# A recommender's three-layer network with the pairs of row tiles shifted by one tile

**Profile.** One profiled execution on the slowest core, in us unless ns is written; L12 is line 12 of the kernel. 1 busy time (PEld: TensorE's weight loads), 2 busy tenths in 40 slices (PEclk: granted clock), 3 DMA queues, 4 the chain that ended last, 5 costly groups with the idle time before them and its releaser, 6 DMA issues.

```text
span 57.0 us, 1169 instructions
## 1 busy us (share of the span) xinstructions
PE 51.8 (91%) x404; PEld 48.4 (85%) x404; DVE 33.7 (59%) x113; ACT 29.2 (51%) x65; POOL 34.9 (61%) x43
## 2 busy tenths in 40 slices
PE   1999479979999999999999999999999999999930
PEld 1784258869999999999999999999999999899720
DVE  4356863632694269546934891599169736944760
ACT  0099826569556627490938193648506360543500
POOL 6167777776777777777776777777777600001600
PEclk9999999999999999999999999999999999999996
DMA  0175304000000010000000000000000000000000
GB/s 0 16 233 175 62 15 128 20 15 16 8 15 10 15 26 13 11 13 20 10 10 13 19 10 16 11 17 16 17 11 10 16 12 11 0 0 0 0 0 6
DMA packets 2974, 1.45 MB, mean 25 GB/s; under 512 B 1747, under 2 KB 2846, under 8 KB 2969
## 3 DMA queue, kind: packets, MB, share of 16 engines
q0 software_dynamic: 1536, 0.66, 5.7%
q10 hardware_dynamic: 690, 0.53, 3.1%
q1 hardware_dynamic: 742, 0.19, 1.4%
HBM read 4.91 MB, written 0.01 MB: 86 GB/s over the span
## 4 chain that ended last, share of the span: by engine, by line
PE 80%; DMA 8%; issue 4%; DVE 2%; ACT 1%; POOL 0%; DVEq 0%
PE h1p L463 13%; PE h1p L469 12%; PE h1p L464 12%; PE tp L438 11%; PE hT_bank L480 5%; PE h_bank L506 5%; DMA x<-L_rec_item_emb,row_ids 5%; PE h_bank L495 3%; DMA ids<-r_user 3%; PE h_bank L492 3%; PE h_bank L491 3%; PE h1p L449 3%; PE h1p L450 2%; PE h1p L455 1%; PE h_bank L530 1%
## 5 line engine op out<-in xcount | busy, mean ns | idle before, releaser
L181 POOL DMA_INDIRECT x<-L_rec_item_emb,row_ids x16 | 16.4, 1028 | 4.9 <-issue 4.9
L181 POOL DMA_INDIRECT x<-L_rec_user_emb,row_ids x15 | 15.0, 998 | 4.6 <-issue 4.6
L212 ACT ACTIVATE xT_hi<-tp 128x512 fp32r<-128x512 f32 x14 | 8.4, 598 | 15.8 <-PE tp L438 15.8
L463 PE MATMUL h1p<-w_hi,xT_hi 128*128 128x260 f32 x56 | 15.5, 304 | 0.0
L289 DVE TENSOR_TENSOR xT_lo<-tp,xT_hi 128x512 fp32r<-128x512 f32 x14 | 9.6, 685 | 9.1 <-ACT xT_hi L212 9.1
L464 PE MATMUL h1p<-w_lo,xT_hi 128*128 128x260 f32 x56 | 14.4, 283 | 0.0
L464 PEld LDWEIGHTS h1p<-w_lo,xT_hi 128*128 128x128 f32 x56 | 10.6, 190 | 0.0
L463 PEld LDWEIGHTS h1p<-w_hi,xT_hi 128*128 128x128 f32 x56 | 10.6, 189 | 0.0
L469 PE MATMUL h1p<-w_hi,xT_lo 128*128 128x260 f32 x56 | 10.1, 302 | 0.0
L208 ACT ACTIVATE x<-end_rows 128x512 f32<-128x512 f32 x14 | 8.8, 627 | 0.0
L438 PE MATMUL tp<-ident,x 128*128 128x128 f32 x56 | 8.4, 272 | 0.0
(11 more groups left out here) (105 smaller groups left out, 75.4 us busy)
## 6 DMA issues: line engine op xcount, KB each, us to landing
w<-L_rec_dW ACTq DMA_DIRECT2D x2, 256.0 KB, 3.1
x<-L_rec_user_emb,row_ids POOLq DMA_INDIRECT x16, 2.5
x<-L_rec_item_emb,row_ids POOLq DMA_INDIRECT x16, 2.4
w<-L_rec_dW SPq DMA_DIRECT2D x1, 128.0 KB, 2.1
vec_rows<-L_rec_cw SPq DMA_DIRECT2D x2, 2.0 KB
w<-L_rec_dW SPq DMA_DIRECT2D x1, 32.0 KB, 1.9
ids<-r_item ACTq DMA_DIRECT2D x1, 8.0 KB, 1.9
ids<-r_user SPq DMA_DIRECT2D x1, 8.0 KB, 1.8
```

Of the source, the lines that this page charges most:

```text
L181: pool.indirect_dma_start(out=x[:, t, table, :], out_offset=None, in_=TABLES[table], in_offset=bass.IndirectOffsetOnAxis(ap=row_ids[:, tab ...
L212: nc.scalar.activation(xT_hi[:, t, :, :], tp[t % 2][:, :], ACT.Copy).then_inc(hi_ready, 1)
L463: mm(h1p[t % 2][:, 0:W], xT_hi[:, t, c, :], w1_hi[:, c, :], start=(c == 0), stop=False)
```

**Timings so far.**

- time, median of 3 runs (range): 58.65 us (58.49 to 59.15)
- profiled execution: its time, its span, granted clock: 58.86 us, 57.0 us, 0.992
- PE busy, 0 to 7.26 us: 5.17 of 7.26 us
- PE busy, 7.26 to 14.40 us (tiles 0 and 1): 6.44 of 7.14 us
- PE busy, 14.40 to 51.84 us (layer 1 of tiles 2 to 15): 37.44 of 37.44 us
- PE busy, 51.84 to 57.00 us (tail): 2.76 of 5.16 us
- VectorE, ACT, POOL busy over the span: 33.7, 29.2, 34.9 us
- one operation of `split_h1`: high part, low part: 479 ns, 474 ns (14 of each)
- gather of tile 3's item rows: issue starts; median from issue to landing: 13.12 us; 2.4 us
- weights for the transposes of tile 3 begin to load: 15.55 us

**Task.**

```python
ue, ie = user_emb[user], item_emb[item]          # 2048 rows of 256 from each table
x0 = jnp.concatenate([ue, ie], axis=-1)          # 2048 x 512
x1 = x0 * (x0 @ cw1)[:, None] + x0
x2 = x0 * (x1 @ cw2)[:, None] + x1
h = relu(x0 @ dW1 + db1)                         # 512 -> 256
h = relu(h @ dW2 + db2)                          # 256 -> 128
h = relu(h @ dW3 + db3)                          # 128 -> 64
out = jnp.concatenate([x2, h], axis=-1) @ Wo + bo
```

**Change tried.** Tile 0 goes alone through layers 2 and 3, and the pairs are now tiles 1 and 2, 3 and 4, up to 13 and 14, with tile 15 alone at the end. For tiles 0 and 15 h1 is kept unsplit. On the load queue the weights of layers 2 and 3 stand behind the vectors' rows and ahead of the biases, without a wait. The transposes of the biases and the spreading of the tail row (b3, Wo's deep part, bo) move into the head, between the two halves of tile 0. In the body, layer 3 of the pair before stands behind layer 1's hi products of the odd tile, and layer 2 of a pair between the lo products of the odd tile and the hi products of the next even one. For the last pair, b3 is put into a bank early and layer 3 adds to it; tile 15 has b3 added by VectorE. The gathers are as before.

```diff
 # load queue
+            sp.dma_start(w2[:, :, :], dW2.rearrange("(c p) n -> p c n", p=P)).then_inc(w2_landed, 16)
+            sp.dma_start(w3[:, :], dW3).then_inc(w3_landed, 16)
             sp.dma_start(bias_rows[0:C2, :], row(db1)).then_inc(bias_landed, 16)
...
-            sp.wait_ge(early_T_done, 1)
-            sp.dma_start(w2[:, :, :], dW2.rearrange("(c p) n -> p c n", p=P)).then_inc(w2_landed, 16)
-            sp.dma_start(w3[:, :], dW3).then_inc(w3_landed, 16)
 # ScalarE
-            for p in range(1, PAIRS):
-                hi_of(2 * p)
-                keep_h1(2 * p - 1)
-                fill(2 * p + 4)
-                hi_of(2 * p + 1)
-                keep_h1(2 * p)
-                fill(2 * p + 5)
-                keep_h2(p - 1)
+            for q in range(1, PAIRS):
+                hi_of(2 * q + 1)
+                keep_h1(2 * q)
+                fill(2 * q + 5)
+                hi_of(2 * q + 2)
+                keep_h1(2 * q + 1)
+                fill(2 * q + 6)
+                keep_h2(q)
+            hi_of(LAST)
+            keep_h1(LAST - 1)
...
 # VectorE
+            def relu_alone(i, parts, done, counts):
+                for n in range(C2):
+                    dve.wait_ge(done, counts[n])
+                    nc.vector.tensor_scalar(h1_alone[:, i, n, :], parts[n], neg_b1[:, n:n + 1], None,
+                                            ALU.max).then_inc(h1_alone_ready, 1)
...
+            for q in range(1, PAIRS):
+                lo_of(2 * q + 1)
+                split_h1(q)
+                lo_of(2 * q + 2)
+                add_b3(q - 1)
+                deep_scores(q - 1)
+            add_b3(PAIRS - 1)
+            deep_scores(PAIRS - 1)
+            lo_of(LAST)
+            split_h1(PAIRS)
+            relu_alone(1, hT_last, hT_last_done, (1, 2))
...
             dve.wait_ge(h3_last_done, 1)
-            nc.vector.tensor_tensor(z3[:, LAST, 0, :], h3_last[0], b3_rows, ALU.add).then_inc(z3_ready, 1)
+            nc.vector.tensor_tensor(z3[:, LAST, :], h3_last, b3_rows, ALU.add).then_inc(z3_ready, 1)
 # TensorE
+            def layer2_alone(i, out, done):
+                for c in range(C2):
+                    pe.wait_ge(h1_alone_ready, C2 * i + c + 1)
+                    last = mm(out, w2[:, c, :], h1_alone[:, i, c, :], start=(c == 0), stop=(c == C2 - 1))
+                last.then_inc(done, 1)
...
             transpose_early(0, 0)
-            keep_warm(1)
+            biases_to_columns()
+            spread_tail_row()
             transpose_early(0, 1)
...
             early_layer1_lo(1, 0)
+            transpose_h1(0)
+            fold_b1()
             early_layer1_hi(1, 1)
+            early_layer1_lo(1, 1)
+            pe.wait_ge(bias_ready, 1)
+            layer2_alone(0, h2p[:, 0:P], h2_done)
             transpose_tile(2)
-            early_layer1_lo(1, 1)
-            for p in range(1, PAIRS):
-                transpose_h1(2 * p - 2)
-                if p == 1:
-                    fold_b1()
-                if p >= 2:
-                    layer3(p - 2)
-                layer1_hi(2 * p, range(CH))
-                transpose_h1(2 * p - 1)
-                layer1_hi(2 * p, range(CH, C1))
-                transpose_tile(2 * p + 1)
-                if p == LAST:
-                    spread_b3_last()
-                layer1_lo(2 * p)
-                layer2(p - 1)
-                layer1_hi(2 * p + 1, range(C1))
-                if p < LAST:
-                    transpose_tile(2 * p + 2)
-                layer1_lo(2 * p + 1)
-            transpose_h1_last(0)
-            layer3(LAST - 1)
-            transpose_h1_last(1)
-            for s in range(S):
-                layer2_last(s)
-            for s in range(S):
-                layer3_last(s)
+            spread_b3_last()
+            layer1_hi(2, range(C1))
+            transpose_tile(3)
+            layer1_lo(2)
+            for q in range(1, PAIRS):
+                transpose_h1(2 * q - 1)
+                layer1_hi(2 * q + 1, range(CH))
+                transpose_h1(2 * q)
+                layer1_hi(2 * q + 1, range(CH, C1))
+                layer3(q - 1)
+                transpose_tile(2 * q + 2)
+                layer1_lo(2 * q + 1)
+                layer2_hi(q)
+                layer2_lo(q)
+                layer1_hi(2 * q + 2, range(C1))
+                if q == PAIRS - 1:
+                    layer3(q)
+                transpose_tile(2 * q + 3)
+                layer1_lo(2 * q + 2)
+            transpose_h1(LAST - 2)
+            layer1_hi(LAST, range(CH))
+            transpose_h1(LAST - 1)
+            layer1_hi(LAST, range(CH, C1))
+            layer1_lo(LAST)
+            layer2_hi(PAIRS)
+            transpose_h1_last()
+            layer2_lo(PAIRS)
+            pe.wait_ge(lo_ready, TILES - EARLY - 1)
+            layer2_alone(1, h2_last_p, h2_last_done)
+            layer3_pair_last()
+            layer3_last()
```

More of the change, by code:

```diff
@@ L26, in recommender @@
     N = S * P
-    PAIRS = TILES // S
+    PAIRS = TILES // S - 1
     CH = HALF // P
@@ L31, in recommender @@
     TABLES = (user_emb, item_emb)
-    LAST = PAIRS - 1
+    LAST = TILES - 1
     W = H1 + 4
@@ L87, in recommender @@
         h1_lo = sb("h1_lo", [P, 2, C2, N], f32r)
-        h1_last = sb("h1_last", [P, S, C2, P])
+        h1_alone = sb("h1_alone", [P, 2, C2, P])
         h2 = sb("h2", [P, 2, N])
-        z3 = sb("z3", [P, PAIRS, S, H3])
-        y3 = sb("y3", [P, PAIRS, S, H3])
+        h2_last = sb("h2_last", [P, P])
+        z3 = sb("z3", [P, TILES, H3])
+        y3 = sb("y3", [P, TILES, H3])
         deep = sb("deep", [P, TILES])
@@ L105, in recommender @@
         early_bank = [tp[0], tp[1], hT_bank, spare_bank]
-        hT_last = [[hT_bank[:, 0:P], hT_bank[:, P:2 * P]], [h1p[0][:, 0:P], tp[1][:, 0:P]]]
-        h2_last = [h2_bank[:, 0:P], tp[0][:, 0:P]]
-        h3_last = [hT_bank[:, 0:H3], spare_bank[:, 0:H3]]
+        hT_last = [h1p[0][:, 0:P], tp[1][:, 0:P]]
+        h2_last_p = tp[0][:, 0:P]
+        h3_pair_last = spare_bank[:, 0:S * H3]
+        h3_last = hT_bank[:, 0:H3]
         ids_landed = [sem("user_ids_landed"), sem("item_ids_landed")]
@@ L129, in recommender @@
         h1_done, h1_kept, h1_last_kept, hT_done, hT_last_done = sem("h1_done"), sem("h1_kept"), sem("h1_last_kept"), sem("hT_done"), sem("hT_last_done")
-        h1_hi_ready, h1_lo_ready, h1_last_ready = sem("h1_hi_ready"), sem("h1_lo_ready"), sem("h1_last_ready")
+        h1_hi_ready, h1_lo_ready, h1_alone_ready = sem("h1_hi_ready"), sem("h1_lo_ready"), sem("h1_alone_ready")
         h2_done, h2_ready, h3_done, z3_ready, deep_ready = sem("h2_done"), sem("h2_ready"), sem("h3_done"), sem("z3_ready"), sem("deep_ready")
@@ L221, in keep_h1, with keep_h2 @@
                 nc.scalar.activation(h1[:, t, :], h1p[t % 2][:, 0:W], ACT.Copy).then_inc(h1_kept, 1)
-            def keep_h2(p):
-                act.wait_ge(h2_done, p + 1)
-                if p == 0:
+            def keep_h2(q):
+                rows = P if q == 0 else N
+                act.wait_ge(h2_done, q + 1)
+                if q == 0:
                     act.wait_ge(b2_ready, 1)
-                if p >= 2:
-                    act.wait_ge(h3_done, p - 1)
-                nc.scalar.activation(h2[:, p % 2, :], h2p, ACT.Relu, bias=b2_folded[:, 0:1]).then_inc(h2_ready, 1)
+                if q >= 2:
+                    act.wait_ge(h3_done, q - 1)
+                nc.scalar.activation(h2[:, q % 2, 0:rows], h2p[:, 0:rows], ACT.Relu, bias=b2_folded[:, 0:1]).then_inc(h2_ready, 1)
             for table in range(2):
@@ L240, in _ @@
             early_hi_of(0, 1)
+            early_hi_of(1, 0)
             fill(3)
-            early_hi_of(1, 0)
             keep_h1(0)
             early_hi_of(1, 1)
-            fill(4)
             act.wait_ge(w2_landed, 16)
             nc.scalar.activation(w2_hi[:, :, :], w2[:, :, :], ACT.Copy).then_inc(w2_hi_ready, 1)
+            fill(4)
+            keep_h1(1)
+            keep_h2(0)
+            hi_of(2)
             fill(5)
-            for p in range(1, PAIRS):
-                hi_of(2 * p)
-                keep_h1(2 * p - 1)
-                fill(2 * p + 4)
-                hi_of(2 * p + 1)
-                keep_h1(2 * p)
-                fill(2 * p + 5)
-                keep_h2(p - 1)
+            fill(6)
+            for q in range(1, PAIRS):
[8 more added lines that the diff above has]
+            keep_h1(LAST - 1)
             act.wait_ge(h1_done, TILES)
             for cols in (slice(0, P), slice(P, W)):
-                nc.scalar.activation(h1[:, TILES - 1, cols], h1p[(TILES - 1) % 2][:, cols], ACT.Copy).then_inc(h1_last_kept, 1)
-            for s in range(S):
[L261 to L264, removed]
+                nc.scalar.activation(h1[:, LAST, cols], h1p[LAST % 2][:, cols], ACT.Copy).then_inc(h1_last_kept, 1)
+            keep_h2(PAIRS)
+            act.wait_ge(h2_last_done, 1)
```

(163 more changed lines are left out.)

**Predicted.** From tile 2 on TensorE was taken to bound the kernel, busy 37.44 of 37.44 us. Work -0.42, waits +1.96 and tail +0.45 sum to +2.0 us, so 60.6 us, between 59.2 and 61.4.

**Effect.** The kernel now needs 2.9% more time.

The changed kernel takes 60.30 us (median of four runs, 60.12 to 60.89) beside 58.57 us before: a ratio of 1.0288, 95% interval 1.0193 to 1.0384.

The account below looks back on a forecast made before the run.

Parts of the forecast that it names:

- The waits: Body, q = 1 to 6 and tile 15: TensorE must wait for ScalarE's xT_hi before layer 1; seven times 0.28, 1.96 us.
- the strongest way to the other side: Body: xT_hi's handoff hides behind passes in TensorE's pipeline, no wait appears; with shorter work and old tail length, 58.0 us.
- The work that leaves: Tile 3 to layer 1's end: TensorE loses more work (layer 2, b3 row) than comes in; -0.42 us.
- The tail: After layer 1: tile 15's relu queues behind four split operations, its z3 addition joins the last chain; +0.45 us.
- The head: Before the body: gains little, as tile 3's rows, issued at 13.12 us, land about 15.5; nothing earlier starts it sooner.
- The early loads of the weights of layers 2 and 3: Load queue at the start: beside W1 they could hold back the first gathers; wanted only later, so given no time.

**Why the prediction came out.**

The forecast was 60.6 us, slower by 2.0; measured were 60.30 us, slower by 1.7. The main cause is the one it named. In the body TensorE waits seven times, 0.28 to 0.29 us each at the weight load, until ScalarE has written xT_hi (the rounded copy of a transposed tile) of an odd tile, because layer 3 of another pair no longer stands between the transposes of that tile and its layer 1. That lengthens a pair of tiles from 5.39 to 5.63 us. Three runs show it. With layer 3 back in its old place the changed kernel took 58.71 us, and the kernel before is at 58.57. With layer 3 moved behind the odd tile's hi products (layer 1's products of xT_hi) and nothing else, the kernel before took 60.02 us. With xT_hi written and signalled in two halves, and TensorE's order left as changed, the changed kernel took 58.65 us.

Step by step:

- **The waits, forecast 7 times 0.28, 1.96 us.** The mechanism and the count were right, and the write did not hide behind the products still in TensorE's pipeline, which was the strongest way to the other side; the size was a little high. Writing xT_hi in two halves, which leaves almost nothing of the seven, gave 1.65 us back, and six of them put into the old kernel cost 1.4: 0.23 to 0.24 each. The traces say about the same. A pair grew from 5.39 to 5.63 us. From the transposes of tile 3 to the end of layer 1 the changed order took 37.04 us in an execution where no gather held it up (with the weights of layers 2 and 3 loaded late) and 35.55 with the two halves: 1.49 us, 0.21 a wait. The idle time listed at the weight load is 0.29. The first product behind layer 3 took 0.17 to 0.18 us in the chain of the kernel before, where the others took 0.12; that this goes with layer 3 would account for the difference. What a stop costs is read from the period, not from the idle time at one load.
- **The work that leaves, forecast -0.42 us from tile 3 to the end of layer 1.** About right: with the waits gone (two halves), that stretch in the chain runs from 15.90 to 51.45, 35.55 us, where it ran from 15.82 to 51.84, 36.02 us, before: -0.47 us.
- **The tail, forecast +0.45 us.** It measured +0.29, and half of the reason was wrong. The relu of tile 15 does stand behind VectorE's split of the last pair's h1 (four operations), but the split ends at 54.33 us, and the first half of the transposed h1 of tile 15 is there only at 54.37, so nothing is lost: the relu ended 1.40 us behind layer 1, and 1.38 before. VectorE's addition of b3, now in the last chain, is nearly the whole of it (0.27).
- **The head, forecast to gain little because tile 3's rows land at about 15.5 us.** Layer 1 of tile 2 began at 14.41, before at 14.37, so no gain is right, but the reason was not. The issue for tile 3's item rows moved from 13.12 to 12.62, because two of the issues ahead of it took 1.26 and 1.20 us before and 1.01 and 1.00 after; tile 3 was transposed from 15.38, and no load waited for its rows. What sets this start is when the first gather lets tile 0 be transposed. From that load to the first of layer 1 of tile 2 it took 7.00 to 7.09 us in the four profiled executions with the new head, and 7.11 and 6.94 in the two with the old.
- **The early loads of the weights of layers 2 and 3, given no time because these are wanted only later.** That was too little: the traces show the first gather held back. It took 4.1 to 4.2 us to land in the three profiled executions with the early loads and 3.7 to 3.8 in the three without, and tile 0's transposes began at 7.41 to 7.60 us and 7.05 to 7.26. With these loads put late, the changed kernel took 60.01 us, 0.29 less; the ranges of the two overlap, so the time itself does not show it.

In the profiled executions the kernel with two halves began tile 3's transposes 0.08 us later than the kernel before (15.90 and 15.82). With -0.47, +1.65 and +0.29 that sums to +1.55 us, beside +1.73 by the medians. The 0.18 left is how the two profiled executions lie to their medians: 0.29 us above it before, 0.11 with the two halves. In the profiled execution of the changed kernel one gather took 3.9 us and held TensorE for 0.94; if other executions have some of this, it is in the 1.65. That the whole came within 0.3 us is in part luck: waits and tail were taken 0.3 and 0.16 us too high, and the early loads, left out, made up for some of it.

That TensorE stood still at six of the seven waits with layer 3's matmuls ready behind the waiting product (for tile 5 their input was written by 20.70 us, and the wait ended at 23.17) agrees with a page of the Trainium skill, "TensorE: Matmul & The Clock Gate", section "The mechanism", by which matmuls start and end in program order; here the awaited block is itself the weight to be loaded, and the load waited too, as the 0.29 us show.

**What to carry to other kernels.**

On an engine that is full, an operation that merely stands between a producer and its consumer can be what hides the write in between. Before it is moved, compare in the trace when the consumer could start without it and when the write lets it start: here the last weight load left in the gap was over at 16.55 us, and the write let the next one go at 16.83. Adding up durations is not enough: the work left in the gap (0.48 + 0.22 us) is only 0.04 short of the write with its two signals (0.03 + 0.60 + 0.11), since the products of a load end later than the load (16.78 and 16.55 us here). Where the order has to change, a consumer that needs only half of the tile can be let go by half of the write: it costs the other engine 0.06 us a tile and gave back 1.65 of the 1.73 us here.

**What the runs showed of the hardware.**

A ScalarE copy in two parts cost less than was expected. From PSUM to SBUF, 512 columns took 0.60 us and 256 took 0.38, which is 0.86 ns a column and 0.16 us fixed; two halves in a row took 0.66 together, so 0.10 of the second fixed share overlaps. The relu of layer 2, whose bias is an operand with one value a partition, took 0.47 us for 256 columns and 0.37 for 128: 0.83 ns a column and 0.26 us fixed. The Trainium skill, "ScalarE: Activation LUTs", section "Rules for kernel authors", budgets about 0.83 ns an element and about 0.3 us for each operation with such a bias. The relu agrees with it; the copies have no such operand.

Gathers do not land evenly. In each of the six profiled executions two to four of the 31 gathers behind the first took 3.0 to 3.9 us from issue to landing, where the median is 2.4 to 2.5. In a body paced at 2.6 us a tile for gathers and 2.7 to 2.8 for TensorE, one of them, at 3.9 us, held TensorE for 0.94 us; the others show no such wait there.
